# One gating product instead of two, rows of two batches side by side, and part of the experts' outputs loaded before the last stage

## The chip, the cores and the metric

The kernel runs on one core of one Trainium2 chip. The metric is the device time of one execution in microseconds (us); lower is better. In the text PE is TensorE, PEld its weight loads, DVE VectorE, ACT ScalarE, POOL GpSimd and SP SyncE, which here issues nearly all DMAs. Every weight load and matmul whose operands are plain float32 appears twice in the trace: the 256 matmuls of line 2086 stand there as 512.

## The reference

32 sequences of 256 tokens go through three steps; the width is 192. Cut to what matters here:

```python
h = tok(x)                                  # sin/cos of ranks of the kept tokens
h = h + attn(layernorm(h))                  # random-feature attention, 12 heads
# the last step, on groups of 64 tokens (batch b, group G):
xn = l2norm(x) * scale * gamma_in;  xg = xn.reshape(b, G, 64, d)
phi = l2norm(slots1) * scale                # 8 experts x 16 slots
logits1 = einsum('bGgd,esd->bGges', xg, phi)
disp1 = softmax(logits1, axis=2)            # over the 64 tokens
comb1 = softmax(logits1.reshape(b, G, g, 128), -1)     # over all 128 slots
slots = einsum('bGgd,bGges->bGesd', xg, disp1)
yn = l2norm(slots) * scale * gamma2
out2 = expert_mlp(yn)                       # per expert: inner mixing, GELU MLP, inner mixing
out = einsum('bGPd,bGgP->bGgd', out2, comb1)
h = h + out
```

## The kernel before

The program is four blocks, one after another, with a barrier between them: `encode`, `attend`, `experts`, `combine`. In each block every engine has its own list of instructions in a fixed order; semaphores tie them together. Batches are worked in pairs (16 pairs of two batches of 256 tokens); a pair has 512 tokens.

**encode** (0 to 73 us) makes the token features in four chunks of eight batches. PE broadcasts the ranks of one batch at a time into one of four PSUM banks (`ranks(c)`, line 235), and DVE (`count`, line 323) and ACT (line 406) count against them. After `ranks(0)` PE waits for all small weights (`s_w`) and folds `W_qkv` (lines 255 and 259); `ranks(1)` comes behind that.

**attend** (73 to 526 us) ends with the gates, one pair per iteration. For pair i PE turns the normalised rows (`XNT`, line 745), computes the logits with tokens on the partitions (`LOG`, line 756: 8 matmuls of 128 columns into bank 2) and once more with slots on the partitions (`LOGT`, line 764: 2 matmuls of 512 columns into bank 3). DVE subtracts the maximum over slots from the first (`comb`, lines 921 and 925) and the maximum over tokens from the second (`disp`, lines 930 and 936). PE turns both (`CT` line 770, `DT` line 776) into the same banks, ACT takes the exponentials (lines 1064 and 1070), PE forms the slots (`SLOTS`, line 794, two halves), DVE and ACT copy them out (945, 1076), ACT sums squares (1083), POOL takes the power (1170), and DVE scales (`yn_`, line 952). SP stores per pair, in this order: the combine gates (line 575), the slots (577), and two small copies of expert 0's slots (582, 583). ACT's exponential of pair i+2 waits until the gates of pair i are stored, since both use one buffer.

**experts** (526 to 1384 us) runs eight experts; the list `BOTH` interleaves the back half of expert k (`up`, `down`, `back`) with the front half of expert k+1. The last expert (`LAST`) has no front beside it. There SP also brings what the last block needs into `arena`: per pair of batches the residual rows (`h2_d`, line 1397) and the combine gates (`combT_d`, line 1398), one pair at every odd `up`, three at every odd `down`, until 16 are out. The expert's weights come through the same SP queue: `w1r` (lines 1381, 1383) is split by ACT (1868) and POOL (1993) before PE may use it. `back` (1646) writes the expert's outputs, which SP stores to `o2_d` (line 1447) with the 16 rows of each expert side by side: 128 rows of 1536 numbers per pair of batches.

**combine** (1384 to 1444.6 us): SP loads the 16 pairs of `o2_d` (line 2069), each row cut in eight pieces of 192 numbers, because the tile has a 193rd column of ones behind each piece. For each pair PE does 16 matmuls of 32 output rows by 193 columns (line 2086); the 193rd column is the sum of the gates. DVE takes its reciprocal (2101), then scales and adds to the residual in four instructions (2106), and ACT's queue stores the result (2113).

## Time and profile before

| | us |
|---|---|
| median of 3 runs | 1450.78 (1446.59 to 1453.72) |
| the profiled execution, its own time | 1446.46 |
| its span in the profile | 1444.6 |
| mean granted PE clock | 0.955 of full |

The span holds the instructions alone; the profiled execution's time is 1.9 us more. Its 40 slices are 36.1 us each. The profile's first part gives each engine's busy share, its second part the same by slice, and its fourth part follows the chain that ended last. A busy share is an average over the blocks: what an edit is worth has to be read from the block in which it lies.

### The profile page before, as it was taken

Reading aid. Unit: us, or ns where it says so; the run is one execution under the profiler, and the core shown is the slowest. Engines: PE = TensorE matmul, PEld = TensorE weight load, DVE = VectorE, ACT = ScalarE, POOL = GpSimd, SP = SyncE. Lnnn points to the kernel's source line nnn. Section 1 sums busy time; section 2 is a strip of 40 time slices with the busy share of each in tenths; the row PEclk is TensorE's granted clock in tenths of the full one; section 3 lists DMA queues with packets and bytes.
Section 4 is the critical chain, followed back from the end, with each engine's and each line's share of the span. In section 5 each row is a group of like instructions: output and inputs, shape, how many; then the busy total and the mean of one; then the engine's idle time right before and its main releaser. Section 6 shows DMA issues by size and latency. Waiting matters only on the chain. (4 is left out here: it accounts for less than half of the span.)

```text
span 1444.6 us, 27578 instructions
## 1 busy us (share of the span) xinstructions
PE 1289.8 (89%) x9688; PEld 1068.3 (74%) x9688; DVE 932.9 (65%) x1863; ACT 733.1 (51%) x1536; POOL 501.5 (35%) x431
## 2 busy tenths in 40 slices
PE   3399999999799987899999999999999999998745
PEld 2266666666477766788888898898888888897633
DVE  7728888888868867547556556565566475562234
ACT  5376666666257754645544545546455455443100
POOL 2613555555532232332332422523323323322100
PEclk8589999999899999999999999999999999999967
DMA  2000000000035560432624626326226336236789
GB/s 45 0 2 24 23 24 23 24 23 18 18 106 165 165 183 19 121 89 82 188 75 118 169 68 166 120 73 188 80 84 192 85 84 189 75 114 203 237 266 306
DMA packets 169002, 152.92 MB, mean 106 GB/s; under 512 B 26960, under 2 KB 163440, under 8 KB 168912
## 3 DMA queue, kind: packets, MB, share of 16 engines
q1 hardware_dynamic: 164560, 145.45, 35.0%
q10 hardware_dynamic: 4352, 6.29, 1.2%
q8 instruction: 54, 0.88, 0.3%
q14 instruction: 36, 0.29, 0.1%
HBM read 95.07 MB, written 41.94 MB: 95 GB/s over the span
## 5 line engine op out<-in xcount | busy, mean ns | idle before, releaser
L1993 POOL TENSOR_TENSOR x_w1l<-x_w1r,x_w1h 128x1024 fp32r<-128x1024 f32 x64 | 152.5, 2383 | 246.5 <-ACT x_w1h L1868 246.5
L1939 ACT ACTIVATE x_gl<-pair,x_b1T 128x512 f32<-128x512 f32 x128 | 88.0, 687 | 235.5 <-PE pair L1612 235.4
L1792 DVE SCALAR_TENSOR_TENSOR x_av<-pair,x_b1T,x_gl 128x512 f32<-128x512 f32 x128 | 95.9, 749 | 153.7 <-ACT x_gl L1939 153.0
L1628 PE MATMUL pair<-x_w2r,x_av 128*128 128x192 f32 x1024 | 177.9, 327 | 6.9 <-DVE x_av L1792 6.3
L1628 PEld LDWEIGHTS pair<-x_w2r,x_av 128*128 128x128 f32 x1024 | 166.6, 190 | 9.5 <-DVE x_av L1792 8.0
L1608 PE MATMUL pair<-x_sAh,x_w1h 128*128 128x512 f32 x256 | 111.5, 435 | 10.0 <-POOL x_w1l L1993 7.3
L1609 PE MATMUL pair<-x_sAl,x_w1h 128*128 128x512 f32 x256 | 101.3, 396 | 0.0
L1610 PE MATMUL pair<-x_sAh,x_w1l 128*128 128x512 f32 x256 | 101.1, 395 | 0.0
L1611 PE MATMUL pair<-x_sB,x_w1h 128*128 128x512 f32 x256 | 100.9, 394 | 0.0
L1612 PE MATMUL pair<-x_sB,x_w1l 128*128 128x512 f32 x256 | 100.7, 393 | 0.0
L869 DVE RECIPROCAL a_rden<-a_den 128x256 f32<-128x256 f32 (+1 forms) x32 | 81.5, 2547 | 3.5 <-ACT a_den L1024 3.2
L1692 DVE TENSOR_REDUCE arena<-arena 128x128 f32<-128x512 f32 x64 | 67.4, 1094 | 13.0 <-ACT arena L1872 13.0
L1570 PE MATMUL pair<-arena 128*128 128x128 f32 x512 | 66.3, 278 | 7.4 <-ACT arena L1916 7.4
L2022 POOL TENSOR_TENSOR x_exd<-x_exd,x_rzi 128x512 f32<-128x512 f32 x32 | 33.3, 1040 | 113.9 <-DVE x_rzi L1763 113.9
L1570 PEld LDWEIGHTS pair<-arena 128*128 128x128 f32 x512 | 62.0, 192 | 10.5 <-ACT arena L1916 9.8
L980 ACT ACTIVATE a_fs<-pair,cst 128x1024 f32<-128x1024 f32 x48 | 53.4, 1112 | 28.0 <-PE pair L617 28.0
L1868 ACT ACTIVATE x_w1h<-x_w1r 128x1024 fp32r<-128x1024 f32 x64 | 67.2, 1049 | 0.0
L1531 PE MATMUL pair<-arena 128*128 128x128 f32 x512 | 64.1, 280 | 1.3 <-issue 1.3
L1148 POOL TENSOR_SCALAR a_xc<-a_h,a_mv,a_f 128x192 f32<-128x192 f32 x64 | 63.6, 1008 | 1.7
L1608 PEld LDWEIGHTS pair<-x_sAh,x_w1h 128*128 128x128 f32 x256 | 48.5, 189 | 20.6 <-POOL x_w1l L1993 7.4
L1531 PEld LDWEIGHTS pair<-arena 128*128 128x128 f32 x512 | 61.6, 196 | 2.7 <-issue 2.0
L2016 POOL TENSOR_TENSOR x_s_sr<-x_s_sv,half 128x4 f32<-128x4 f32 x32 | 32.2, 1007 | 89.4 <-DVE x_s_sv L1701 88.7
(244 smaller groups left out, 3161.4 us busy)
## 6 DMA issues: line engine op xcount, KB each, us to landing
x_w1r<-in_L_ffn_w SPq DMA_DIRECT2D x64, 256.0 KB, 3.2
x_w1r<-in_L_ffn_w SPq DMA_DIRECT2D x128, 128.0 KB, 3.0
yn_d<-a_qp SPq DMA_DIRECT2D x16, 768.0 KB, 3.3
x_w2r<-in_L_ffn_w SPq DMA_DIRECT2D x32, 384.0 KB, 3.3
x_oS<-x_os SPq DMA_DIRECT2D x128, 96.0 KB, 2.2
c_o2b<-o_d SPq DMA_DIRECT2D x16, 768.0 KB, 11.4
arena<-yn_d SPq DMA_DIRECT2D x14, 768.0 KB, 7.9
h_d<-a_h SPq DMA_DIRECT2D x16, 384.0 KB, 2.5
```

Source lines behind the costliest of these rows:

```text
L869: v.reciprocal(rden[:, cols], den[:, cols]).then_inc(o_rcp, 1)
L1531: ins = mm(bank[5][:, j * P:(j + 1) * P], ykT[:, c, t * P:(t + 1) * P], seT[:, c, t, :], start=c == 0, stop=c == 1)
L1570: ins = mm(bank[slots2_bank(k, i)][:, j * P:(j + 1) * P], yk[:, 4 * q + j, c * P:(c + 1) * P], dm[:, 4 * q + j, :], start=True, stop=True)
L1608: mm(out, wh[:, 0, c, cols], sAh[:, e, :], start=True, stop=False)
L1609: mm(out, wh[:, 0, c, cols], sAl[:, e, :], start=False, stop=False)
L1610: mm(out, wl[:, 0, c, cols], sAh[:, e, :], start=False, stop=False)
L1611: mm(out, wh[:, 1, c, cols], sB[:, e, :], start=False, stop=False)
L1612: ins = mm(out, wl[:, 1, c, cols], sB[:, e, :], start=False, stop=True)
L1628: ins = mm(out, av[:, (NHC * e + h) % (NHC + 2), cols], w2r[e % 2][:, h, :], start=h == 0, stop=h == NHC - 1)
L1792: v.scalar_tensor_tensor(av[:, n % (NHC + 2), :], bank[n % 2][:, :], b1T[:, c:c + 1], gl[n % 2][:, :], ALU.add, ALU.mult).then_inc(u_act, 1)
L1939: f_(gl[n % 2][:, :], bank[2 + n % 2][:, :], ACT.Gelu_apprx_tanh, bias=b1T[:, c:c + 1]).then_inc(u_gl, 1)
L1993: p.tensor_tensor(w1l[j % 2][:, :, :, :].rearrange("p a c n -> p (a c n)"), w1r[j % 2][:, :, :, :].rearrange("p a c n -> p (a c n)"), w1h[ ...
```

## The change

The change has six parts.

1. In `encode` PE does `ranks(1)` ahead of the wait for the weights and the fold.
2. In the gates `LOG` is gone. ACT copies `LOGT`'s result from PSUM to SBUF (`raw_`), PE turns the copy (`LT`, four transposes) into bank 2 for `comb`, and `disp` reads the copy instead of PSUM. The order of all engines in the iteration changes with it: `disp` now precedes `comb`, and both exponentials of a pair precede the squares.
3. `h2_d` and `combT_d` hold the rows of two batches side by side: a partition's row of a store or load is one piece of 3072 and 2048 bytes, where it was two of 1536 and 1024.
4. `wsh`, `wsl`, `mh`, `ml`, `sAh`, `sAl`, `sB` lie in one tile, `homes`. In the last expert SP loads into it the rows 0 to 111 (experts 0 to 6) of six pairs (twelve batches) of `o2_d` (`load_early`); the loads of `h2_d` and `combT_d` go two pairs at an odd `up`, and so end earlier.
5. `combine` loads only rows 112 to 127 of those six pairs, and whole rows of 6144 bytes of the other ten.
6. The column of ones is gone. 64 matmuls with one column each, ahead of everything else, sum the gates into bank 7, and DVE takes one reciprocal of all 64 columns.

```diff
         ranks(0)
+        ranks(1)
...
-    h2_d = nc.dram_tensor("h2_d", (NB, P, R, D), F32).ap()
-    combT_d = nc.dram_tensor("combT_d", (NB, P, S), F32).ap()
+    h2_d = nc.dram_tensor("h2_d", (NB // 2, P, 2, R, D), F32).ap()
+    combT_d = nc.dram_tensor("combT_d", (NB // 2, P, 2, S), F32).ap()
...
-        def LOG(i):
+        def LOGT(i):
             pe.wait_ge(t_ev, i + 1)
-            if i == 0:
-                pe.wait_ge(q_exp, NC_ * NI)
-            else:
-                pe.wait_ge(c_exp, i)
-            for t in range(4):
-                for c in two:
-                    ins = mm(bank[2][:, t * P:(t + 1) * P], xnT[i % 2][:, (4 * c + t) * P:(4 * c + t + 1) * P],
-                             phiT[:, c, :], start=c == 0, stop=c == 1)
-            ins.then_inc(l_mm, 1)
-
-        def LOGT(i):
             if i:
                 pe.wait_ge(d_exp, i)
+            else:
+                pe.wait_ge(q_exp, NC_ * NI)
             for c in two:
                 ins = mm(bank[3], phiT[:, c, :], xnT[i % 2][:, 512 * c:512 * c + 512], start=c == 0, stop=c == 1)
             ins.then_inc(lT_mm, 1)
 
+        def LT(i):
+            pe.wait_ge(l_ev, i + 1)
+            if i:
+                pe.wait_ge(c_exp, i)
+            for t in range(4):
+                ins = tr(bank[2][:, t * P:(t + 1) * P], lraw[i % 2][:, t * P:(t + 1) * P], ident)
+            ins.then_inc(l_mm, 1)
...
+        def raw_(i):
+            act.wait_ge(lT_mm, i + 1)
+            if i < 2:
+                act.wait_ge(y_h2, 2 * NI - 2 + 2 * i)
+            else:
+                act.wait_ge(l_mm, i - 1)
+                act.wait_ge(g_sub, 2 * i - 3)
+            f(lraw[i % 2], bank[3], ACT.Copy).then_inc(l_ev, 1)
...
+            if i:
+                ss_(i - 1, 0)
+            if i + 1 < NI:
+                raw_(i + 1)
+            if i:
+                ss_(i - 1, 1)
             if i + 2 < NI:
                 xnT_(i + 2)
-            if i + 1 < NI:
-                comb(i + 1)
             copy_(i)
             if i + 1 < NI:
                 disp(i + 1)
-            ss_(i, 0)
-            ss_(i, 1)
+                comb(i + 1)
+        ss_(NI - 1, 0)
+        ss_(NI - 1, 1)
 
     @block.gpsimd
...
+EARLY_AT = {("up", 11): (0,), ("up", 13): (1,), ("up", 15): (2, 3), ("down", 7): (4, 5)}
...
+        def load_early(n):
+
+            if n == 0:
+                for i in range(4):
+                    sp.wait_ge(s_o2[i], 16 * 2 * (NE - 1))
+            if n == 2:
+                sp.wait_ge(u_mm, 16 * NE)
+            rows = slice(0, (NE - 1) * NS)
+            sp.dma_start(early_outputs(g["homes"])[rows, n, :, :].rearrange("p q d -> p (q d)"),
+                         g["o2_d"].rearrange("t e s b q d -> t (e s) (b q d)")[n, rows]).then_inc(g["late"], 16)
...
-                    for n in range(late, min(late + (1 if name == "up" else 3), NB // 2)):
+                    for n in range(late, min(late + (2 if name == "up" else 3), NB // 2)):
                         load_late(n)
                         late = n + 1
+                elif f is None:
+                    for n in EARLY_AT.get((name, i), ()):
+                        load_early(n)
...
-                sp.dma_start(o2[:, n, :, 0:D], g["o2_d"].rearrange("t e s b q d -> t (e s) (b q) d")[n]).then_inc(done, 16)
+                rows = slice((NE - 1) * NS if n < EARLY else 0, P)
+                sp.dma_start(o2[n][rows, :, :].rearrange("p q d -> p (q d)"),
+                             g["o2_d"].rearrange("t e s b q d -> t (e s) (b q d)")[n, rows]).then_inc(done, 16)
...
-        pe.wait_ge(g["late"], 32 * NP)
+        pe.wait_ge(g["late"], 32 * NP + 16 * EARLY)
         for n in range(NP):
+            for b in two:
+                for r in two:
+                    at = (n * 2 + b) * R + r
+                    ins = nc.tensor.matmul(bank[7][:, at:at + 1], cT[:, 2 * n + b, r * P:(r + 1) * P], ones[:, :],
+                                           start=True, stop=True)
+        ins.then_inc(c_mm, 1)
+        for n in range(NP):
+            if n == 3:
+                pe.wait_ge(c_rz, 2)
...
-        v.memset(o2[:, :, :, D], 1.0).then_inc(c_rz, 1)
+        v.memset(ones[:, :], 1.0).then_inc(c_rz, 1)
+        dve.wait_ge(c_mm, 1)
+        v.reciprocal(rz[:, :, :, :].rearrange("p n b r -> p (n b r)"), bank[7][:, 0:Z]).then_inc(c_rz, 1)
+        dve.wait_ge(c_rz, 2)
         dve.wait_ge(g["late"], 32 * NP)
         for n in range(NP):
-            w = n % 4
-            t = pair[w][:, :].rearrange("p (b x) -> p b x", b=2)[:, :, 0:R * XW].rearrange("p b (r d) -> p b r d", r=R)
-            dve.wait_ge(c_mm, n + 1)
-            if n >= 4:
-                dve.wait_ge(c_ev, n - 3)
-            v.reciprocal(rz[:, w, :, :], t[:, :, :, D]).then_inc(c_rz, 1)
-            dve.wait_ge(c_rz, n + 2)
+            t = pair[n % 4][:, :].rearrange("p (b x) -> p b x", b=2)[:, :, 0:R * D].rearrange("p b (r d) -> p b r d", r=R)
+            dve.wait_ge(c_mm, n + 2)
...
```

What PE issues in the gates, in one iteration in the middle (`a_hb` is the tile that holds the copy of the logits, `a_fs` the turned rows, `a_xn` the normalised rows; counts are before the doubling of float32). Before:

```order
L756 MATMUL pair<-phiT,a_fs 128x128 x8
L745 MATMUL pair<-cst,a_xn 96x128 x8
L764 MATMUL pair<-a_fs,phiT 128x512 x2
L794 MATMUL pair<-a_xn,a_qp 128x193 x8
L770 MATMUL pair<-cst,a_qp 128x128 x4
L794 MATMUL pair<-a_xn,a_qp 128x193 x8
L776 MATMUL pair<-cst,a_qp 128x128 x4
```

And the same iteration now:

```order
L762 MATMUL pair<-a_fs,phiT 128x512 x2
L752 MATMUL pair<-cst,a_xn 96x128 x8
L770 MATMUL pair<-cst,a_hb 128x128 x4
L800 MATMUL pair<-a_xn,a_qp 128x193 x16
L782 MATMUL pair<-cst,a_qp 128x128 x4
L776 MATMUL pair<-cst,a_qp 128x128 x4
```

The eight matmuls of `LOG` are replaced by four transposes of `a_hb`, and both turns of the subtracted logits now stand behind the two halves of `SLOTS`.

ACT in the same place (`a_qp` the exponentials, `a_ssq` the squares). Before, one iteration:

```order
L1058 ACTIVATE a_fs<-pair 96x1024
L1064 ACTIVATE a_qp<-pair 128x512
L1076 ACTIVATE arena<-pair 128x772
L1070 ACTIVATE a_qp<-pair 128x512
L1083 ACTIVATE arena,a_ssq<-arena 128x193 x4
```

And now:

```order
L1087 ACTIVATE arena<-pair 128x772
L1081 ACTIVATE a_qp<-pair 128x512
L1075 ACTIVATE a_qp<-pair 128x512
L1094 ACTIVATE arena,a_ssq<-arena 128x193 x4
L1069 ACTIVATE a_hb<-pair 128x512
```

The exponential that waits for a stored buffer (line 1064, now 1075) stood ahead of the copy of the slots; it now stands ahead of the first four squares, and behind those comes the copy of the next pair's logits (1069).

PE at the start of `combine`, before:

```order
L1646 MATMUL pair<-x_oS,x_cmT 128x192 x16
L126 UNCONDITIONAL_BRANCH
L2071 UNCONDITIONAL_BRANCH
L2086 MATMUL pair<-c_o2b,arena 32x193 x256
L128 UNCONDITIONAL_BRANCH
```

And now:

```order
L1691 MATMUL pair<-x_oS,x_cmT 128x192 x16
L131 UNCONDITIONAL_BRANCH
L2121 UNCONDITIONAL_BRANCH
L2129 MATMUL pair<-c_ones,arena 128x1 x64
L2145 MATMUL pair<-homes,arena 32x192 x96
L2145 MATMUL pair<-c_o2b,arena 32x192 x160
L133 UNCONDITIONAL_BRANCH
```

64 matmuls with a full 128 by 128 stationary operand and one moving column stand ahead of the 256 that were there.

## Rows read from the trace of the kernel before

**Rows 1.** The page: busy us, share and instructions; and the chain that ended last.

```profile
PE 1289.8 (89%) x9688; PEld 1068.3 (74%) x9688; DVE 932.9 (65%) x1863; ACT 733.1 (51%) x1536; POOL 501.5 (35%) x431
...
SPq 2%; DMA 1%; PE 0%; DVE 0%; issue 0%; DVEq 0%
```

**Rows 2.** Timeline, PE and DVE in `combine`: start us, us, engine, line.

```profile
1389.25 2.80 PE L2086 MATMUL pair<-c_o2b,arena 128*32 128x193 f32 x32 [8.79 <-DMA c_o2b<-o_d]
...
1411.61 6.98 PE L2086 MATMUL pair<-c_o2b,arena 128*32 128x193 f32 x96 [10.08 <-DMA c_o2b<-o_d]
...
1418.86 4.13 PE L2086 MATMUL pair<-c_o2b,arena 128*32 128x193 f32 x96 [0.26 <-DMA c_o2b<-o_d]
...
1420.66 1.39 DVE L2106 SCALAR_TENSOR_TENSOR arena<-pair,c_rzb,arena 128x192 f32<-128x192 f32 x4
...
1422.17 1.40 DVE L2106 SCALAR_TENSOR_TENSOR arena<-pair,c_rzb,arena 128x192 f32<-128x192 f32 x4
...
1440.27 1.39 DVE L2106 SCALAR_TENSOR_TENSOR arena<-pair,c_rzb,arena 128x192 f32<-128x192 f32 x4
```

**Rows 3.** Stretches: us, busy of five engines, clock, DMA share, GB/s.

```profile
1330.00:1335.00 5.00, 5.00 (x28) 4.53 (x27) 1.00 (x2) 1.63 (x2) 1.14 (x1) 1.00 1.07 360
...
1387.00:1391.00 4.00, 1.75 (x24) 1.30 (x28) 0.00 (x0) 0.00 (x0) 0.00 (x0) 0.50 1.10 338
...
1425.00:1430.00 5.00, 2.82 (x64) 1.98 (x64) 2.50 (x10) 0.00 (x0) 0.00 (x0) 1.00 1.08 390
...
1383.00:1384.00 1.00, 0.00 (x0) 0.00 (x0) 0.00 (x0) 0.00 (x0) 0.00 (x0) 0.67 0.00 0
...
1397.00:1398.00 1.00, 1.00 (x32) 0.67 (x24) 0.96 (x4) 0.00 (x0) 0.00 (x0) 1.00 1.11 328
```

**Rows 4.** Groups by line: a weight load, and two reciprocals by form.

```profile
L1570 PEld LDWEIGHTS pair<-arena 128*128 128x128 f32 x512 | 62.0, 192 | 10.5 <-ACT arena L1916 9.8
...
L869 DVE RECIPROCAL a_rden<-a_den 128x256 f32<-128x256 f32 x16 | 28.0, 1752 | 3.5 <-ACT a_den L1024 3.2
...
L2101 DVE RECIPROCAL c_rzb<-pair 128x4 f32<-128x4 f32 x16 | 2.9, 179 | 32.2 <-PE pair L2086 32.1
```

**Rows 5.** Timeline, the last expert: its weights, `back` on PE, SP's first load of `combine`.

```profile
1336.92 1.26 SPq L1383 DMA_DIRECT2D x_w1r<-in_L_ffn_w  x2
...
1349.27 1.05 ACT L1868 ACTIVATE x_w1h<-x_w1r 128x1024 fp32r<-128x1024 f32 x1
...
1373.57 6.88 PE L1646 MATMUL pair<-x_oS,x_cmT 128*128 128x192 f32 x32 [4.89 <-DMA x_oS<-x_os]
...
1383.95 12.38 SPq L2069 DMA_DIRECT2D c_o2b<-o_d  x7
```

**Rows 6.** Timeline, one period of the gates (with SP's issues for it).

```profile
463.01 0.35 SPq L577 DMA_DIRECT2D yn_d<-a_qp  x1
...
465.29 0.62 SPq L575 DMA_DIRECT2D combT_d<-a_qp  x1
...
465.38 0.69 DVE L925 TENSOR_TENSOR a_qp<-pair,a_mx 128x512 f32<-128x512 f32 x1
...
468.98 0.60 ACT L1064 ACTIVATE a_qp<-pair 128x512 f32<-128x512 f32 x1 [1.70 <-DMA combT_d<-a_qp]
...
469.86 1.87 PEld L756 LDWEIGHTS pair<-phiT,a_fs 96*128 96x128 f32 x16
...
471.95 0.69 DVE L921 TENSOR_REDUCE a_mx<-pair 128x4 f32<-128x512 f32 x1 [0.79 <-PE pair L756]
...
472.68 0.69 DVE L925 TENSOR_TENSOR a_qp<-pair,a_mx 128x512 f32<-128x512 f32 x1
```

**Rows 7.** Timeline, `encode`, PE and DVE around the fold.

```profile
17.67 2.93 PE L255 MATMUL pair<-e_wraw,cst 96*128 96x384 f32 x4 [1.71 <-DMA arena<-in_L_ffn_gamma]
...
22.15 0.48 DVE L323 TENSOR_SCALAR_CACHE_REDUCE e_junk<-pair,e_kk 128x256 f32<-128x256 f32 x1 [2.69 <-PE pair L235]
...
28.60 0.48 DVE L323 TENSOR_SCALAR_CACHE_REDUCE e_junk<-pair,e_kk 128x256 f32<-128x256 f32 x1
```

More of the change, by code:

```diff
@@ L34 @@
 ARENA = NB * (R * D + S)
+EARLY = 6
+PAIR = 2 * GQ * D
+FRONT_HOMES = 2 * (2 * E2 * D) + 4 * (2 * P)
+HOMES = FRONT_HOMES + 3 * E2 * NG * M2
 TWO_PI = 2.0 * np.pi
@@ L261, in _ @@
         ins.then_inc(s_wf, 1)
-        ranks(1)
         ranks(2)
@@ L525, in attend @@
     sqj = [kpf[:, 2 * SW + XW * j:2 * SW + XW * (j + 1)] for j in range(2 * GQ - 1)] + [kvT[:, 0, 0:XW]]
+    lraw = [t[:, :, :, :].rearrange("p b r d -> p (b r d)")[:, 0:4 * P] for t in hb]
     xnT = [fs[i][0:F, :, :, :].rearrange("p r a n -> p (r a n)") for i in two]
@@ L773, in DT @@
         def DT(i):
-            pe.wait_ge(d_sub, i + 1)
+            pe.wait_ge(g_sub, 2 * i + 1)
             for t in range(4):
@@ L798, in _ @@
         XNT(0)
-        LOG(0)
         LOGT(0)
         XNT(1)
+        LT(0)
+        DT(0)
         CT(0)
-        DT(0)
         for i in range(NI):
             if i + 1 < NI:
-                LOG(i + 1)
+                LOGT(i + 1)
             if i + 2 < NI:
@@ L816, in _ @@
                 DT(i + 1)
+                CT(i + 1)
         pe.wait_ge(t_ev, NI)
@@ L954, in yn_ @@
             ins.then_inc(sl_y, 1)
+        disp(0)
         comb(0)
-        disp(0)
         for i in range(NI):
             if i + 1 < NI:
+                disp(i + 1)
                 comb(i + 1)
@@ L962, in _ @@
                 yn_(i - 1, 0)
-            if i + 1 < NI:
-                disp(i + 1)
-            if i:
                 yn_(i - 1, 1)
@@ L1086, in _ @@
         xnT_(0)
+        raw_(0)
         xnT_(1)
+        disp(0)
         comb(0)
-        disp(0)
         for i in range(NI):
+            if i:
[4 more added lines that the diff above has]
+                ss_(i - 1, 1)
             if i + 2 < NI:
                 xnT_(i + 2)
-            if i + 1 < NI:
-                comb(i + 1)
             copy_(i)
@@ L1227, in late_views, with early_outputs @@
             arena[:, NB * R * D:ARENA].rearrange("p (b s) -> p b s", b=NB))
+def early_outputs(homes):
+    return homes[:, 0:EARLY * PAIR].bitcast(F32).rearrange("p (n q x) -> p n q x", n=EARLY, q=2 * GQ)
 def experts(nc, ctx, sem, sb, bank, g):
@@ L1256, in experts, with until_early @@
     mT = front(P, 1, 2, ROWS)[:, 0]
-    wsh, wsl = (sb(n, [P, 2, E2 * D], F32R) for n in ("wsh", "wsl"))
-    mh = [sb(f"mh{i}", [P, 2, P], F32R) for i in two]
-    ml = [sb(f"ml{i}", [P, 2, P], F32R) for i in two]
+    in_homes = [0]
+    def until_early(b, c):
+        in_homes[0] += b * c
+        return g["homes"][:, in_homes[0] - b * c:in_homes[0]].rearrange("p (b c) -> p b c", b=b)
+    wsh, wsl = (until_early(2, E2 * D) for _ in two)
+    mh = [until_early(2, P) for i in two]
+    ml = [until_early(2, P) for i in two]
+    assert in_homes[0] == FRONT_HOMES and EARLY * PAIR <= HOMES and 2 * PAIR <= FRONT_HOMES
     s_ss = sb("s_ss", [P, E2])
@@ L1276, in experts @@
     sqj = dm.rearrange("p t n -> p (t n)")[:, TE * P - E2 * D:].rearrange("p (e d) -> p e d", e=E2)
-    sAh = sb("sAh", [P, E2, ROWS], F32R)
-    sAl = sb("sAl", [P, E2, ROWS], F32R)
-    sB = sb("sB", [P, E2, ROWS], F32R)
+    sAh, sAl, sB = (until_early(E2, ROWS) for _ in range(3))
     w1r = [sb(f"w1r{i}", [P, 2, 2, UC]) for i in two]
@@ L2051, in combine @@
     NP = NB // 2
-    XW = D + 1
-    LOADS = (0, 1, 3, 5, 8, 11, 13, 15, NP)
+    LOADS = (0, 3, EARLY, 8, 10, 12, 14, 15, NP)
     STORED = 16 * 2 * NE
-    o2 = sb("o2b", [P, NP, 2 * GQ, XW])
-    rz = sb("rzb", [P, 4, 2, R])
+    early = early_outputs(g["homes"])
+    o2b = sb("o2b", [P, NP - EARLY, 2 * GQ, D])
+    o2 = [early[:, n] for n in range(EARLY)] + [o2b[:, n] for n in range(NP - EARLY)]
+    ones = sb("ones", [P, 1])
+    rz = sb("rzb", [P, NP, 2, R])
+    Z = 4 * NP
     h2, cT = late_views(g["arena"])
@@ L2085, in _ @@
                         c = r * P + 32 * q
-                        ins = nc.tensor.matmul(bank[2 * (n % 4) + b][32 * q:32 * q + 32, r * XW:(r + 1) * XW],
-                                               cT[:, 2 * n + b, c:c + 32], o2[:, n, GQ * b + q, :], start=True, stop=True)
+                        ins = nc.tensor.matmul(bank[2 * (n % 4) + b][32 * q:32 * q + 32, r * D:(r + 1) * D],
+                                               cT[:, 2 * n + b, c:c + 32], o2[n][:, GQ * b + q, :], start=True, stop=True)
             ins.then_inc(c_mm, 1)
@@ L2105, in _ @@
                     row = h2[:, 2 * n + b, r, :]
-                    ins = v.scalar_tensor_tensor(row, t[:, b, r, 0:D], rz[:, w, b, r:r + 1], row, ALU.mult, ALU.add)
+                    ins = v.scalar_tensor_tensor(row, t[:, b, r, :], rz[:, n, b, r:r + 1], row, ALU.mult, ALU.add)
             ins.then_inc(c_ev, 1)
```

34 lines of the change are left out of this document (17 added, 17 removed).

## The prediction

> **What bounds the kernel now.** I read the page first. PE is busy for 89% of the span, yet the chain that ended last lies wholly in the last block and is SP and DMA [rows 1]. So the question is not what PE's work costs in general, but what ends last in the three places that the change touches. I then took the timeline of `combine`, the stretches with DMA rates, and the timeline of one gate iteration and of `encode`.
>
> `combine` is bound by transfers. SP's first load is issued at 1383.95 [rows 5], PE first works at 1389.25 after 8.79 us of idle and later stands still again for 10.08 and 4.69 us (the first two of these idles are in [rows 2]), each time for a load. The DMA share is 1.08 to 1.10 throughout, at 338 GB/s while only loads run and 390 GB/s when stores are in flight as well [rows 3]. 12.58 MB come in and 6.29 MB go out. The last of DVE's four-instruction groups starts at 1440.27; it ends at 1441.67 and the span ends 2.9 us later.
>
> The gates are bound by PE. The period, from one subtraction (line 925) to the next, is 472.68 - 465.38 = 7.30 us [rows 6]. In it DVE has one gap, 0.79 us for `LOG`; ACT's wait for the stored gates (1.70 us) ends 0.3 us after the turn it also needs. PE has no gap longer than a wait for its own results.
>
> `encode` is bound by DVE and ACT, with one gap on DVE of 2.69 us, for `ranks(1)`, which stands behind the fold [rows 7].
>
> **The change part by part.** All times are against the profiled execution, 1446.46 us (span 1444.6 plus 1.9). That is 4.3 us below the median of the runs, and at their lowest; at the end I add the 4.3 us.
>
> *encode: -1.8 us.* `ranks(1)` no longer waits. DVE's `count(1)` started at 22.15 after 2.69 us of idle, so it starts at 19.5. Now the fold, 17.67 to 21.65 or 4.0 us, stands before `ranks(2)`. `ranks(1)` ends at about 22.3 (its last banks come free as DVE counts, 2.4 us for three batches), the fold at 26.4, and `count(2)` can start at about 26.8 instead of 28.60. What is left is 1.8 us. Bounds: 0, if later joins on POOL hide it, and 2.7, the whole gap.
>
> *Gates: -6.3 us.* PE loses `LOG` (1.87 us [rows 6]) and gains four transposes, about 0.45 us as one pair of turns takes in the same stretch; its period would be 5.9 us. That is more than can be had, since other loops end later:
> - DVE's own work in a period is 7.30 - 0.79 = 6.51 us. The inputs of `disp` now come from SBUF; I give that nothing (bounds 0 and 0.2).
> - ACT gains one copy of 128x512, 0.6 us like the exponential, on some 5.8 us.
> - The store loop. When DVE has finished the slots of pair j (time T), SP issues them, two small copies, and then the gates of j+1: 465.29 - 463.01 = 2.28 us. ACT could use the buffer at 468.98, another 3.69 us later [rows 6]. Before, that wait was beside PE's work. Now it stands ahead of the first four squares (1.4 us) and the copy of the logits, and `disp` waits for that copy. The loop: 2.28 + 3.69 + exponential 0.63 + squares 1.4 + copy 0.65, then `disp` 1.45, `comb` 1.45, and the slots' two scalings 1.4 each, = 14.3 us from T of pair j to T of pair j+2, or 7.15 per pair. The store is now 128 rows of 2048 bytes instead of 256 of 1024; I take 0.4 us off it: 6.95 per pair.
> So the period falls from 7.30 to 6.95: 15 x 0.35 = 5.2 us. The start of the stage has a `LOG` less ahead of the first slots, at half clock in part: -1.1. Sum -6.3. Bounds: 7.15 per pair (-3.4 in all) and DVE's 6.51 (-13).
>
> *Last expert: +0.7 us.* The pairs go two per `up`. w1's last piece is issued at 1336.92; ahead of it in the queue are some 4.2 MB issued from 1326 on, 12 us at 360 GB/s [rows 3], so it lands by about 1341, and ACT takes it at 1349.27 [rows 5]. The cover is 8 us; beyond it each us of lateness would cost one. Early loads are 4.13 MB. The first four end before the last `down`; the last two (1.38 MB, 4 us) are issued behind the last shuffle and run beside `back` (1373.57 to 1380.45) and its stores. Those stores keep the DMA engines half busy, and catch up; I take 0.7 us, bounds 0 and 3.
>
> *combine: -18.0 us.* In three steps.
> (a) The sums. 64 matmuls are 128 loads of 128x128 and 128 matmuls of one column. No row has one moving column. From above: each takes a whole weight load, 192 ns [rows 4]. From below: the matmuls of 32 output columns run at 4.13 us for 96 or 43 ns apiece [rows 2]. The nearest row has the same weights and 128 columns: 16 in 1.87 us, so (1.87 - 0.19)/15 = 112 ns [rows 6]. I take that: 128 x 0.112 = 14.3 us at full clock. The clock has fallen to half at 1383.3 and in `combine` came back some 3 to 6 us after PE resumed (the stretch at 1397 is the first at full [rows 3]); 4 us at half cost 2 more. From 1384.2 the sums run to 1400.5. Before, PE idled for the first 5 us of this; the other 11 are new on the path.
> (b) The pairs. The reciprocal of 64 columns is 0.179 + 60 x (1752 - 179)/252 ns = 0.55 us [rows 4], beside PE's first pair (32 x 0.043 = 1.4). DVE's group per pair was 1.51 us with its reciprocal [rows 2], 1.34 without. First group at 1401.9, 16 x 1.34 = 21.4, last store 2.9: 1426.2.
> (c) The transfers. 8.45 MB come in now (12.58 less 4.13). At 338 GB/s from 1385.8 to the first store at 1403.3, 5.9 MB are in; the other 2.55 MB and 6.29 MB of stores at 390 GB/s end at 1426.0. So both ends meet at 1426, which is 18.4 before 1444.6; for waits of one on the other I take 0.4.
> Row 112 to 127 loads go to 16 partitions only; nothing in the trace shows such a load of this size, bounds 1.8 us for all six (full rate) and 24 (each as slow as the small copies in the gates, whose landing is about 4 us). They are covered by the sums up to 16 us.
>
> On row length the Trainium skill has a rule that speaks against a gain. In the trace the rate of loads with rows of 768 bytes is 338 GB/s, and with rows of 1536 and 1024 bytes beside weights it is 360 [rows 3]. The Trainium skill (DMA: Bandwidth & Descriptors, Specifications) says that from 512 bytes per descriptor up a transfer runs at line rate; by it the 6144-byte rows buy nothing. By the rule step (c) is 8.45 MB at 338 GB/s, as above; by the trend of the rows it is 8.45 MB at 360 or more, 1.5 us earlier, and the sums hide that either way.
>
> Sum: -1.8 - 6.3 + 0.7 - 18.0 = -25.4. 1446.46 - 25.4 = 1421.1; plus 4.3 is **1425.4 us** for the median.
>
> **The rivals.**
> - *Half clock throughout the sums.* A one-column matmul may not bring the clock back. For: the clock is at 0.50 when they start. Against: PE is as busy as in the rows where it came back. The sums then take 128 x 0.224 = 28.7 us, to 1412.9; the first pairs at half clock (2.3 us each: 6.98 us for three [rows 2]) add 2.5; the end is 1412.9 + 1.4 + 2.5 + 21.4 + 2.9 = 1441. `combine` gives 3.5 instead of 18: 1440.
> - *The store loop does not hold.* If the gates' store lands 1 us sooner, DVE's 6.51 sets the period: 15 x 0.44 = 6.6 more, 1419. For: the wait before was only 0.3 us past the turn. Against: two small copies and 768 KB of slots stand ahead of it.
> - *Sixteen partitions are slow.* The six small loads take 24 us, the ten others another 23: loads end at 1431, and the last pairs' stores at about 1437. `combine` gives 7.5: 1436.
> - *Slower.* Each of the sums' 128 steps takes a whole weight load at half clock, 2 x 192 = 384 ns: 49 us, to 1433.4. The same 1.4 + 2.5 + 21.4 + 2.9 behind it end at 1461.6, 17 later than before; with the rest (-7.4) the kernel is about 10 us slower: 1460. It turns slower by 0.5% when a step takes over about 0.37 us. For: PE may not overlap a weight load with so short a matmul. Against: in every dense group loads overlap.
>
> **How the numbers follow.** About 0.5% (7.2 us) is what a measurement of this kernel can tell from no change. Forecast 0.62, half clock 0.14, store loop free 0.12, slow sixteen partitions 0.08, slower 0.04. The forecast's own bounds are 1418 to 1433. The range takes in the store loop's and most of the half-clock case: 1415 to 1440. Faster by over 0.5% is all but the last case, less a share of the half-clock case that may end above 1443 through a slower last expert: 0.88; within 0.5%: 0.08; slower 0.04.
>
> **What would show it.** Sums: one block of 128 matmuls of one column of about 16 us at the start of `combine`, with the clock at full in its second half. After it DVE's groups follow at 1.34 us without a wait for a load. Gates: a period near 6.95, DVE idle 0.4 us for the copy of the logits, ACT's exponential (1075) waiting for the gates' store. `encode`: `count(2)` at about 26.8. Last expert: no wait of ACT for w1. The forecast is wrong if PE waits for loads in `combine` after the third pair, if the period is 7.3, or if a step of the sums takes under 60 or over 200 ns.

## The result, and the profile after

The changed kernel takes 1440.18 us (median; 1437.15 to 1443.66) beside 1449.17 us for the kernel before on the same chips, a ratio of 0.9943 with an interval of 0.9931 to 0.9954. It is faster, by 9 us, where 25 were forecast; the forecast was 1425.4 and the range ended at 1440. The profiled execution took 1439.65 us, its span is 1437.5 (before: 1444.6). The table takes both spans apart at the same points of the program. Its gains add up to 7.1 us and not to 9: the profiled execution of the kernel before lay 2.7 us below its median, that of the changed kernel 0.5. One of the ten executions of the kernel with the sums among the products, further down, took 1718.5 us at a mean granted clock of 0.81, and its ratio leaves that one out.

| stretch | before | after | gain | forecast |
|---|---|---|---|---|
| `encode`, to the first product of `attend` | 73.44 | 72.39 | 1.05 | 1.8 |
| to the first turn of `experts` | 529.92 | 523.93 | 4.94 | 6.3 |
| experts, to the last w1 split before the last expert | 1292.96 | 1288.67 | -1.7 | 0 |
| last expert and `back`, to `combine`'s first load | 1383.95 | 1382.88 | -3.2 | -0.7 |
| `combine`, to the end of the span | 1444.6 | 1437.5 | 6.0 | 18.0 |

The second and third column are the end of the stretch, in us from the span's start. Of the 18.3 us that the table misses of the forecast, 12.0 are `combine`'s.

The page of the changed kernel, busy time and the chain that ended last, in the columns of [rows 1]:

```profile
PE 1298.4 (90%) x9624; PEld 1072.6 (75%) x9624; DVE 929.1 (65%) x1848; ACT 741.8 (52%) x1552; POOL 501.4 (35%) x431
...
PE 2%; DVE 1%; DVEq 0%; issue 0%
PE pair L2129 2%; DVE arena L2163 1%; PE pair L2145 0%; DVEq L133 0%; DVE c_ones L2152 0%
```

In [rows 1] this chain was SP and DMA. Now the page names no transfer in it: it is PE's sums (line 2129) and then DVE's groups (line 2163). PE's busy time rose by 8.6 us although the trace has 64 matmul records fewer. The timeline of `combine`, beside [rows 2] and the last of [rows 5] (start us, us, engine, line):

```profile
1382.88 2.66 SPq L2118 DMA_DIRECT2D homes<-o_d  x6
...
1383.07 27.07 PE L2129 MATMUL pair<-c_ones,arena 128*128 128x1 f32 x128 [3.67 <-DVE c_ones L2152]
...
1410.08 10.03 PE L2145 MATMUL pair<-homes,arena 128*32 128x192 f32 x192
...
1413.03 1.39 DVE L2163 SCALAR_TENSOR_TENSOR arena<-pair,c_rzb,arena 128x192 f32<-128x192 f32 x4 [2.29 <-PE pair L2145]
...
1414.98 19.59 DVE L2163 SCALAR_TENSOR_TENSOR arena<-pair,c_rzb,arena 128x192 f32<-128x192 f32 x60 [0.56 <-PE pair L2145]
```

A step is one weight load and one matmul. The sums take 27.07 us for 128 steps, 211 ns each. After them nothing waits for a load, and fifteen groups of DVE follow at 19.59 / 15 = 1.31 us. The stretches, in the columns of [rows 3]:

```profile
1384.00:1390.00 6.00, 6.00 (x30) 6.00 (x30) 0.00 (x0) 0.00 (x0) 0.00 (x0) 0.50 0.97 157
1390.00:1408.00 18.00, 18.00 (x86) 18.00 (x86) 0.00 (x0) 0.00 (x0) 0.00 (x0) 0.50 1.01 414
...
1416.00:1432.00 16.00, 16.00 (x404) 11.86 (x396) 16.00 (x51) 0.00 (x0) 0.00 (x0) 1.00 0.81 292
```

PE is busy without a gap. Its granted clock is at full for the first half microsecond of the sums, then it falls to 0.50 of full, 1.2 GHz, and stays there to the last sum. It is at 1.00 (2.4 GHz) again from 1416, after the products of 192 columns had begun at 1410.08. The loads run at 157 GB/s in the first six microseconds, while the six loads into 16 partitions are under way (they land one after another from 1385.75 to 1390.62), and then at 414 GB/s. The last load lands at 1409.22, 0.9 us before the last sum ends.

The gates, one long period, beside [rows 6]:

```profile
445.32 0.95 DVE L950 COPY arena<-pair 128x772 f32<-128x772 f32 x1
...
445.43 0.34 SPq L584 DMA_DIRECT2D yn_d<-a_qp  x1
...
447.70 0.63 SPq L582 DMA_DIRECT2D combT_d<-a_qp  x1
...
452.02 0.60 ACT L1075 ACTIVATE a_qp<-pair 128x512 f32<-128x512 f32 x1 [1.46 <-DMA combT_d<-a_qp]
...
452.03 0.95 DVE L950 COPY a_fs<-pair 128x772 f32<-128x772 f32 x1
454.51 0.75 DVE L936 TENSOR_REDUCE a_md<-a_hb 128x4 f32<-128x256 f32 x2 [1.53 <-ACT a_hb L1069]
```

DVE's copies come at 445.32, 452.03 and 459.93: periods of 6.71 and 7.90 us, mostly in turn. In the long ones ACT's exponential waits for the stored gates, and DVE then waits 1.53 us for ACT's copy of the logits. The second and the fifteenth of DVE's sixteen copies, before and after:

```profile
419.18 0.96 DVE L945 COPY arena<-pair 128x772 f32<-128x772 f32 x1
...
514.99 0.96 DVE L945 COPY a_fs<-pair 128x772 f32<-128x772 f32 x1
```

```profile
416.36 0.95 DVE L950 COPY arena<-pair 128x772 f32<-128x772 f32 x1
...
510.32 0.95 DVE L950 COPY a_fs<-pair 128x772 f32<-128x772 f32 x1
```

Between them lie thirteen periods: 95.81 us before, a mean of 7.37, and 93.96 after, a mean of 7.23. So of the 4.94 us of this stretch only 1.9 come from these thirteen periods. 1.8 are there by the second copy, 1.1 come in the last period (6.61 before, 5.50 after) and 0.2 behind it.

In `encode`, beside [rows 7], the gap of 2.69 us is gone and one of 1.33 us has come further on:

```profile
19.43 0.48 DVE L328 TENSOR_SCALAR_CACHE_REDUCE e_junk<-pair,e_kk 128x256 f32<-128x256 f32 x1
...
27.55 0.48 DVE L328 TENSOR_SCALAR_CACHE_REDUCE e_junk<-pair,e_kk 128x256 f32<-128x256 f32 x1 [1.33 <-PE pair L240]
```

### The profile page after: what moved, and what is told of

It reads as the page before. It is cut to its first block and busy times, and to the rows that moved or that the text cites. A ratio compares the mean times of both kernels' runs of the same rounds, so it can differ in the third digit from the quotient of the medians.

```text
span 1437.5 us, 27480 instructions
## 1 busy us (share of the span) xinstructions
PE 1298.4 (90%) x9624; PEld 1072.6 (75%) x9624; DVE 929.1 (65%) x1848; ACT 741.8 (52%) x1552; POOL 501.4 (35%) x431
## 3 DMA queue, kind: packets, MB, share of 16 engines
q10 hardware_dynamic: 4352, 6.29, 1.2%
## 5 line engine op out<-in xcount | busy, mean ns | idle before, releaser
L1653 PE MATMUL pair<-homes,x_w1h 128*128 128x512 f32 x256 | 112.3, 439 | 9.0 <-POOL x_w1l L2038 6.6
L1654 PE MATMUL pair<-homes,x_w1h 128*128 128x512 f32 x256 | 102.4, 400 | 0.0
L1656 PE MATMUL pair<-homes,x_w1h 128*128 128x512 f32 x256 | 101.9, 398 | 0.0
L1655 PE MATMUL pair<-homes,x_w1l 128*128 128x512 f32 x256 | 101.9, 398 | 0.0
L1657 PE MATMUL pair<-homes,x_w1l 128*128 128x512 f32 x256 | 101.6, 397 | 0.0
L1820 DVE TENSOR_TENSOR homes<-pair,homes 128x512 fp32r<-128x512 f32 x64 | 44.3, 693 | 44.1 <-ACT homes L1967 42.9
L1615 PEld LDWEIGHTS pair<-arena 128*128 128x128 f32 x512 | 62.0, 191 | 10.5 <-ACT arena L1961 9.8
L1653 PEld LDWEIGHTS pair<-homes,x_w1h 128*128 128x128 f32 x256 | 48.4, 189 | 19.7 <-POOL x_w1l L2038 7.1
```

Of the source, the lines that this page charges most:

```text
L1615: ins = mm(bank[slots2_bank(k, i)][:, j * P:(j + 1) * P], yk[:, 4 * q + j, c * P:(c + 1) * P], dm[:, 4 * q + j, :], start=True, stop=True)
L1653: mm(out, wh[:, 0, c, cols], sAh[:, e, :], start=True, stop=False)
L1654: mm(out, wh[:, 0, c, cols], sAl[:, e, :], start=False, stop=False)
L1655: mm(out, wl[:, 0, c, cols], sAh[:, e, :], start=False, stop=False)
L1656: mm(out, wh[:, 1, c, cols], sB[:, e, :], start=False, stop=False)
L1657: ins = mm(out, wl[:, 1, c, cols], sB[:, e, :], start=False, stop=True)
```

## The experiments

My theory A after this: the sums leave PE's clock at half because their matmuls move one column each, and that is most of the missing 12 us. Rival B: the sums cost what a weight load costs, at any clock. Rival C: the sums only cover a transfer bound that would hold `combine` anyway. Ratios are against the kernel before, timed beside each kernel on the same chip. The kernels ran on different chips, so a difference between two of them is taken between their ratios, times 1449 us. Lengths of `combine` are from one profiled execution each. The code cuts are shortened.

### Wide sums: 128 columns instead of one

```diff
-    ones = sb("ones", [P, 1])
+    ones = sb("ones", [P, 128])
-    ins = nc.tensor.matmul(bank[7][:, at:at + 1], ...)
+    ins = nc.tensor.matmul(bank[7][:, at:at + 128], ...)
```

> The changed kernel with 128 moving columns instead of one in each of the 64 sums (the extra columns are overwritten or never read). Theory A, that work with one moving column leaves TensorE's clock at half: the clock comes back a few us into the sums, which then take 16 to 19 us instead of 27.1, and the kernel is about 9 us faster than the changed one, ratio to before near 0.988. Rival B, that a step takes 0.21 us because the 128-column weight load does, at any clock: the sums stay at 27 us or grow, and the ratio stays at 0.994 or is worse.

Measured: 1427.28 us, ratio 0.9872 (0.9852 to 0.9891), 10.3 us below the changed kernel. Timeline and stretches of its `combine`:

```profile
1378.49 17.09 PE L2129 MATMUL pair<-c_ones,arena 128*128 128x128 f32 x128 [4.33 <-DVE c_ones L2152]
...
1379.00:1383.00 4.00, 4.00 (x21) 4.00 (x20) 0.00 (x0) 0.00 (x0) 0.00 (x0) 0.50 0.96 148
1386.00:1394.00 8.00, 8.00 (x74) 8.00 (x74) 0.00 (x0) 0.00 (x0) 0.00 (x0) 1.00 1.02 417
```

The same 128 steps move 128 times as many columns and take 17.09 us instead of 27.07. Some 5 us pass at half clock, where 21 steps fall on 4 us as in the changed kernel; then the clock is at 1.00 and 74 fall on 8 us, about 107 ns each. PE's busy share was 1.00 in both kernels, and so was PEld's. So the moving columns don't set the length of a step, but with 128 of them the clock came back and with one it did not. Theory A holds, and B falls: at full clock a step takes half the time. `combine` falls from 54.6 to 43.7 us.

It is not the chance of one execution. The block with one column stands in two more kernels below (without early loads, first line; with the store ahead, 26.78 us), the block with 128 in four more, at 16.05 to 16.19 us (both edits together, second line):

```profile
1378.53 27.45 PE L2129 MATMUL pair<-c_ones,arena 128*128 128x1 f32 x128 [3.70 <-DVE c_ones L2152]
...
1375.73 16.19 PE L2135 MATMUL pair<-c_ones,arena 128*128 128x128 f32 x128 [3.65 <-DVE c_ones L2158]
```

Why the clock treats the two blocks differently no run shows.

### Sums among the products

```diff
+    for b in two:
+        for r in two:
+            nc.tensor.matmul(bank[2 * (n % 4) + b][:, R * D + r:R * D + r + 1], cT[...], ones[:, :], ...)
     (the pair's 16 products)
+    v.reciprocal(rz[:, n, :, :], s)          # per pair; the block of sums in front is gone
```

> The changed kernel with the four sums of a pair of batches directly ahead of that pair's 16 matmuls, and one small reciprocal per pair. Theory A (clock): among wide matmuls the clock comes back, a pair costs TensorE 1.3 + 8 x 0.11 = 2.2 us, the stage is 16 x 2.2 + 4 us long and ends about 11 us earlier than in the changed kernel, ratio near 0.987. Rival B (a step costs 0.21 us always): a pair costs 3.0 us, 48 us in all, as long as the changed kernel's 27 + 22, ratio near 0.994.

Measured: 1437.99 us, ratio 0.9944 (0.9921 to 0.9966). From the first pairs at full clock on, one pair's rows are these:

```profile
1397.94 1.51 PE L2140 MATMUL pair<-homes,arena 128*32 128x192 f32 x32
...
1399.38 1.05 PE L2134 MATMUL pair<-c_ones,arena 128*128 128x1 f32 x8
...
1396.00:1428.00 32.00, 32.00 (x543) 25.16 (x536) 20.52 (x66) 0.00 (x0) 0.00 (x0) 1.00 0.77 299
```

The clock came back only at about 1394.8, 9.5 us after PE's first sum. From then on sums of one column among products of 192 run at full clock, eight steps in about 1 us, and the clock stays at 1.00 for 32 us. That speaks for A again, and against B, by which eight steps would take 1.7 us. The time is still no better than the changed kernel's: PE now does sums and products of a pair in turn, 2.42 us per pair, where DVE needs 1.31, and the first pair is held until the first load lands. The block in front had used that wait. My number for A, 0.987, was wrong by this; the clock was right. That the ratio is the 0.994 named for B is a coincidence.

### No sums at all

The reciprocals are a constant and the block of sums is left out, so this kernel does less than the reference asks.

> The changed kernel without the 64 sums; a constant stands in place of the reciprocals, so the division by the sum of the gates is left out. It shows what ends the stage when the sums do not. Theory A: the sums are on the path by all but the first few us. The stage of 54.6 us shrinks to about 38, by VectorE's 16 x 1.34 us and by transfers (8.45 MB in, 6.29 MB out at some 420 GB/s is 35 us). Rival C, that the small loads into sixteen partitions are what the stage waits for behind the sums: it shrinks by less than 8 us.

Measured: 1429.52 us in one execution. Its `combine` takes 42.9 us, and now PE waits for loads:

```profile
1384.51 2.66 SPq L2118 DMA_DIRECT2D homes<-o_d  x6
...
1389.29 10.58 PE L2136 MATMUL pair<-homes,arena 128*32 128x192 f32 x192 [8.13 <-DMA homes<-o_d]
...
1410.23 4.11 PE L2136 MATMUL pair<-c_o2b,arena 128*32 128x192 f32 x96 [1.93 <-DMA c_o2b<-o_d]
```

Transfers hold this stage at 42.9 us, where I had expected 38: DMA stays at a share of 1.02 to 1.04 up to 1418, and the last result's store is issued at 1420.22 and lands 6.7 us later, where in the changed kernel it takes 2.5. So there is a transfer bound, as C says, but not one that explains the 54.6 us: the stage shrank by 11.7 us and not by less than 8. With wide sums it is 0.8 us longer, which is little between two single executions. Of the 54.6 us of the changed kernel, 10.9 are the slow sums (54.6 less the 43.7 with wide ones). The stage I forecast (42.6) lies near both.

### No early loads, with sums of one column

```diff
-EARLY_AT = {("up", 11): (0,), ("up", 13): (1,), ("up", 15): (2, 3), ("down", 7): (4, 5)}
+EARLY_AT = {}
-                rows = slice((NE - 1) * NS if n < EARLY else 0, P)
+                rows = slice(0, P)
```

> The changed kernel without the early loads of seven experts' outputs; the last stage loads all 16 pairs whole. Theory D: with 27 us of sums ahead, the loads are covered either way (12.58 MB at 420 GB/s is 30 us), and the early loads even delay the end of the last expert, so this is 0 to 2 us faster than the changed kernel, ratio 0.993. Rival E: the early loads carry the gain of the last stage, and without them it is 5 to 10 us slower, ratio 1.000.

Measured: 1438.52 us, ratio 0.995 (0.9931 to 0.9969), the same as with them. `combine` takes 56.0 us against 54.6. The ratio lies nearer Theory D's 0.993 than Rival E's 1.000. I concluded that early loads bring nothing, and asked the next kernel.

### No early loads, with wide sums

The two edits above together.

> The sums with 128 moving columns as in the run before, and no outputs loaded during the last expert: all sixteen are loaded whole in combine. Theory D (the early loads buy nothing that the sums don't hide, and now and then hold up the last expert's own loads): sixteen whole loads at about 415 GB/s are 12.6 MB, so they end some 32 us after the first issue; pair n is wanted 17.3 + 1.34 n us after it and is there after 3 + 1.9 n, so no pair waits (15: 37.4 against 31.5). The stage stays at 43.5 to 44.5 us, and the whole within 2 us of the run with early loads: 1425 to 1429, ratio 0.985 to 0.988. Rival (the early loads carry part of the gain): transfers that last 5.4 us longer collide with the stores of the results, the last pairs wait, and the time is 1431 or more, ratio 0.990.

Measured: 1435.18 us, ratio 0.991 (0.9874 to 0.9945). Theory D falls: without early loads the wide sums give 5.8 us, with them 10.3. `combine` takes 50.4 us against 43.7:

```profile
1382.71 3.07 SPq L2118 DMA_DIRECT2D homes<-o_d  x6
...
1418.13 4.10 PE L2145 MATMUL pair<-c_o2b,arena 128*32 128x192 f32 x94 [0.98 <-issue]
1419.69 3.99 DVE L2163 SCALAR_TENSOR_TENSOR arena<-pair,c_rzb,arena 128x192 f32<-128x192 f32 x12 [1.11 <-PE pair L2145]
```

The results' stores, 384 KB each, with the median time to landing, here and in the kernel with wide sums and early loads:

```profile
out<-arena ACTq DMA_DIRECT2D x16, 384.0 KB, 9.2
```

```profile
out<-arena ACTq DMA_DIRECT2D x16, 384.0 KB, 4.5
```

My sum for D had only the loads in it. The results' 6.29 MB go out over the same DMA engines, and the last load lands only at 1419.66. DVE is hardly late: its last group ends 41.0 us after the first load is issued, against 40.1 with early loads. But behind that the stores are still queued: they land one per microsecond, the last at 1432.65, 6.9 us after its issue. What the early loads save, 4.13 MB at 415 GB/s or 10 us, less the slow loads into 16 partitions (six microseconds at 157 GB/s move what 415 would in 2.3, so 3.7 us), is by this estimate 6.3 us; 6.7 were measured. The slow sums had hidden all but 1.4 of it.

### Rows of 768 bytes, sums apart

The kernel before, with the sums in a block of 128 wide steps ahead of the products and one reciprocal of all of them, as in part 6 of the change; its loads stay.

```diff
+    for n, b, r: nc.tensor.matmul(bank[7][:, at:at + 128], cT[...], ones[:, :], ...)
-    bank[...][..., r * XW:(r + 1) * XW], ..., o2[:, n, GQ * b + q, :]
+    bank[...][..., r * D:(r + 1) * D], ..., o2[:, n, GQ * b + q, 0:D]
```

> The kernel before with the sums apart from the sixteen products of a pair, in 128 matmuls of 128 moving columns ahead of the first pair, as in the first of these runs; the loads of the experts' outputs stay as they were, rows of 768 bytes each into a tile of 193 columns. Theory L (the length of a row sets the speed): the loads alone move 330 to 345 GB/s while the sums run, against 412 to 424 with rows of 6144 bytes; 12.6 MB take 37 us, the last lands 41 us after the first issue, and the stage takes 47 to 49 us of the 60.7: 1437 us, ratio 0.992. Rival M (rows of 768 bytes are as fast, and the lower rate of the kernel before came of something else, as the results' stores in between): over 400 GB/s while nothing else moves, a stage of 44 us, 1433 us, ratio 0.989.

Measured: 1448.96 us, ratio 1.0006 (0.998 to 1.0031): no gain. While the loads alone move, beside the same stretch of the kernel with wide sums, no early loads and rows of 6144 bytes (second row):

```profile
1392.00:1404.00 12.00, 12.00 (x106) 12.00 (x106) 0.00 (x0) 0.00 (x0) 0.00 (x0) 0.97 1.11 332
```

```profile
1386.00:1396.00 10.00, 10.00 (x88) 10.00 (x87) 0.00 (x0) 0.00 (x0) 0.00 (x0) 0.96 1.02 420
```

Theory L holds on the speed and fails on the stage, which takes 58.4 us and not 48, and so on the time. Once results go out, PE stands still for a load:

```profile
1426.13 8.75 PE L2097 MATMUL pair<-c_o2b,arena 128*32 128x192 f32 x160 [10.12 <-DMA c_o2b<-o_d]
```

The four kernels make a ladder for `combine` with sums that don't hold the clock down: 60.6 before, 58.4 with the sums apart, 50.4 with whole rows, 43.7 with early loads. The changed kernel has all three and gives 10.9 of it back. Where a stage was profiled in two kernels that share it, its lengths agree: 54.6 in the changed kernel and in the one with the store ahead, 43.7 and 43.6 with wide sums.

### The gates alone

The kernel before with part 2 of the change and nothing else.

> The kernel before with the gating logits computed once (the change of the second loop of attention alone; memory layouts, homes, loads and combine as before). Theory G: this part carries the lead of 5.0 us that the changed kernel gained between the start of attention and the first expert, and nothing downstream eats it: 1444.2 us, ratio 0.9965. Rival (it is given back in the experts, whose first tiles start as the weights arrive): under 2 us remain, ratio 0.999. The copies of VectorE should lie 6.7 and 7.8 us apart in turn, as in the changed kernel.

Measured: 1442.13 us, ratio 0.995 (0.9936 to 0.9964). The experts start at 525.28 instead of 529.92, 4.6 us earlier; DVE's copies stand 6.70 and 7.7 to 8.0 us apart, mostly in turn. By the ratios this part alone gives 7.2 us of the change's 8.3, a little more than Theory G's 5; what it gives beyond the 4.6 us of the start is not explained. So the other five parts together add about 1 us, within the noise of the two ratios: what `combine` gains, 6.0 us in the table, is nearly given back in the experts (-1.7 and -3.2).

### The gates' store ahead of the slots

In words, SP's list for pair i:

```diff
-            sp.wait_ge(c_exp, i + 1);  store combT of pair i
+            store combT of pair i + 1          # pair 0's once, ahead of the loop
             sp.wait_ge(sl_y, 2 * i + 2);  store the slots of pair i
```

> The changed kernel with one edit: SyncE issues the store of combT of batch pair i+1 ahead of the slot means of pair i, not behind them. Theory S (ScalarE's exp waits for the store of two iterations before, which is queued behind the means of the iteration before it: every second period is 7.8 instead of 6.7 us): the waits of 1.46 us for combT go, all periods are 6.70, 15 periods give 15 x (7.26 - 6.70) = 8 us: 1432 us, ratio against the kernel before 0.988. Rival T (another wait stands behind it: VectorE for the raw logits, or the stores of the means): the period stays at 7.1 or above and the whole gives under 2 us, 1438 or more, ratio 0.993.

Measured: 1435.10 us, ratio 0.9908 (0.9874 to 0.9942), 5.1 us below the changed kernel. Three of DVE's copies; from the second (417.54) to the fifteenth (504.73) all stand 6.70 to 6.72 us apart:

```profile
444.37 0.95 DVE L956 COPY arena<-pair 128x772 f32<-128x772 f32 x1
451.07 0.95 DVE L956 COPY a_fs<-pair 128x772 f32<-128x772 f32 x1
457.79 0.95 DVE L956 COPY arena<-pair 128x772 f32<-128x772 f32 x1
```

ACT has no wait for the store left, and the experts start at 518.13, 5.8 us earlier. Theory S holds in kind; its size was 8. The thirteen periods give 93.96 - 87.19 = 6.8 us, and the second copy stands 1.2 us later in this execution. The thirteen periods themselves vary where the loop is left as it was: 91.9 us in the kernel with wide sums.

### Both: wide sums and the store ahead

> The changed kernel with two edits at once: the 128 moving columns in each sum, and the store of combT issued ahead of the slot means. If the two gains are of different parts and add up: 1427.3 us of the first less the 5.1 us of the second, 1422 us, ratio 0.982. If the earlier start of the experts is given back where their loads crowd, 1426 or more, ratio 0.985.

Measured in five rounds: 1422.65 us, ratio 0.9831 (0.9808 to 0.9855). The gains add up: 10.3 and 5.1 us apart, 16.2 together. This version beats both kernels, the one before by 25 us and the changed one by 16 us.

### Early loads behind the last rows of x_oS

In two executions the last `back` waited longer than the 4.89 us of [rows 5]: 10.82 us in the kernel without sums, 9.12 in the one with the store ahead. The stretch before that wait in the kernel without sums, and the wait:

```profile
1352.00:1372.00 20.00, 8.96 (x46) 7.40 (x44) 2.62 (x4) 1.38 (x2) 0.00 (x0) 0.88 1.05 215
...
1373.99 7.17 PE L1691 MATMUL pair<-x_oS,x_cmT 128*128 128x192 f32 x32 [10.82 <-DMA x_oS<-x_os]
```

The DMA share is 1.05 and yet only 215 GB/s move, with early loads into 112 partitions and small rows in flight. The rows of `x_oS` issued from 1340 on take 8.2 us to land there (median), 2.8 in the changed kernel's profile.

```diff
-EARLY_AT = {("up", 11): (0,), ("up", 13): (1,), ("up", 15): (2, 3), ("down", 7): (4, 5)}
+EARLY_AT = {("up", 11): (0,), ("up", 13): (1,), ("down", 7): (2, 3, 4, 5)}
```

> As the run before it, with the early loads of pairs 2 and 3 issued after the last expert's last rows of x_oS, together with those of pairs 4 and 5, instead of ahead of them. Theory Q (the rows of x_oS queue behind early loads that move only 200 to 250 GB/s, so that the last back pass waits 9 to 11 us instead of 4.9 in some executions): the wait is 4.9 us in the trace, and the times are lower by 1 to 4 us and spread less: 1419 to 1421, ratio 0.980. Rival (four early loads on one heap then collide with the stores of the last pass, whose landing releases combine): nothing gained or 1 to 3 us lost.

Measured in five rounds: 1424.17 us, ratio 0.9839 (0.9819 to 0.986): no gain over 1422.65. The wait is 4.92 us as the theory said. But the kernel without this edit had waited only 5.77 us in its own profile, not 9 to 11, so the trace tests the theory little: `back` starts at 1360.71 instead of 1364.06, and 2.5 of these 3.35 us stood already at the last w1 split. The rival's part comes true: the stores of the last pass take 8.2 us to land instead of 2.4, and `combine` starts at 1376.47 instead of 1375.41. The wait on one side of `back` is shorter and on the other side a longer one has come.

## Why the prediction was wrong, point by point

**combine, step (a): wrong, and it decides.** The step of 112 ns was right at full clock (107 measured with wide sums). What failed is "4 us at half cost 2 more": the clock stayed at half for all but the first half microsecond of the 27.07 us, and a step cost 211 ns, over the 200 that I had named as a sign of being wrong. I had argued that PE was as busy as in the rows where its clock had come back [rows 2, 3]. It was busier; but those rows move 193 columns per matmul, and these move one. The "3 to 6 us" were also read short: counted from PE's first product at 1389.25 [rows 2] the clock took over 7 us, with a pause of 1.95 us among them. With wide sums, where the clock came back after some 5 us, the stage takes 43.7 us, near the 42.6 of steps (a) and (b). The rival "half clock throughout the sums" had the mechanism: 28.7 us for the sums (27.07 measured). That its 1440 met the 1440.2 measured is partly luck: it gave `combine` -3.5 where -6.0 came, and the experts took back 4.9 us where it had 0.7. Its chance of 0.14 was too low: the forecast took a cost per step from a row with 128 columns, and expected the clock of wide matmuls for narrow ones.

**Step (b): right.** No wait for the sums' reciprocal, groups of 1.31 to 1.35 us; the first pair was late by 1.5 us more, at half clock.

**Step (c): right in what it bounds, and its size partly by luck.** The stage without sums takes 42.9 us, and my two ends met at 1426 - 1383.95 = 42. Inside it two sizes were off against each other: whole rows run at 414 and not 338 GB/s, and the six small loads take about 6 us at 157 GB/s instead of 1.8 at full rate. The rival "sixteen partitions are slow" (24 us) was far too dear; they cost some 4 us and the sums cover them.

The rule weighed there is not borne out. Rows of 768 bytes move 332 GB/s, rows of 6144 bytes 420, in the same place with PE doing the same. By the Trainium skill (DMA: Bandwidth & Descriptors, Specifications) both are above the 512 bytes from which a transfer is at line rate and would be equal. The measurement decides: a quarter more speed, and `combine` 8.0 us shorter where the sums don't cover it (58.4 to 50.4). The two tiles differ in one more thing, the 193rd column between the short rows, and SP took 42.46 us to issue the sixteen loads of short rows, against 14.4 with whole rows; no run separated these from the length.

**Gates: mechanism right, one term mis-sized, and the gain in other places.** The loop that I added up ran as written, and from the slots' store to the gates' store 2.27 us passed (2.28 forecast). The term that failed is the landing: from the gates' store at 447.70 to the exponential at 452.02 are 4.32 us, where I had 3.69 less 0.4 for the longer rows. The longer rows bought nothing: the median landing of these stores is 3.6 us in both kernels. So the loop is 14.6 us for two pairs and not 13.9. It shows as 6.7 and 7.9, since the wait falls mostly on one of the two buffers. Gain 4.9 instead of 6.3. That these are so close is luck: the periods gave 0.14 us each in thirteen of them, where 0.35 were forecast, and the start and the end of the stage gave 3.1, where 1.1 were. My 7.30 was also a single period; the mean before was 7.37, as a few take 7.6 to 8.1. Part 2 with the store ahead, 6.70 per pair, is close to the 6.51 of the rival "the store loop does not hold".

**encode: right in kind.** DVE's gap is gone at 19.43 (19.5 forecast), and `count(2)` starts at 27.55 instead of 26.8: the fold begins at 22.71 and not at 22.3, and `ranks(2)` stands behind it. 1.05 instead of 1.8 us.

**Last expert: +3.2 instead of +0.7, cause not settled.** ACT never waited for w1, as forecast. Two pieces of the loss are PE's clock. In the changed kernel's profile a stretch of `up` ran at half, 0.63 us for a matmul that takes 0.39:

```profile
1342.10 0.50 PE L1653 MATMUL pair<-homes,x_w1h 128*128 128x512 f32 x1 [1.81 <-POOL x_w1l L2038]
...
1343.61 0.63 PE L1657 MATMUL pair<-homes,x_w1l 128*128 128x512 f32 x1
```

It makes one interval between w1 splits 8.29 instead of 6.76 us, and `back` took 8.06 us instead of the 6.88 of [rows 5]. The same idle of 1.81 us stands in the run with wide sums, where the clock stayed at full and the intervals of this kind were 6.76; the kernel before has one such interval (8.30) itself. Counting from the eighth split from the end, the last stretch took 107.5 us in the kernel before, 108.8 with the gates alone, 110.8 changed, 107.0 with wide sums, 106.4 and 109.3 in the two kernels without early loads, and 112.5 and 111.5 in the two executions with a long wait for `x_oS`. So the early loads may cost something in some executions, up to 6 us, which the last experiment did not show, and the half clock up to 4.3 us (3.1 between the splits and 1.2 in `back`, changed against wide sums); how much of the changed kernel's 3.2 us is which is not settled.

**The middle experts: -1.7, not forecast, open.** Between the same two splits (the first at 571.54 before) the kernel before takes 721.4 us, the gates alone 720.8, the changed kernel 722.5; but the kernel with short rows, which has no `homes`, takes 723.5. A layout cost of `homes` is not shown, and neither is any other cause. The single profile before was 2.7 us below its median, so part of this and of the last expert's loss may be that.

## What to carry to other kernels

When a duration for a new instruction is read off the nearest row, read the clock of that row too, and ask what in the new stretch would bring the clock there: a long block of narrow matmuls ran at half clock for nearly its whole length while PE's busy share was full. Make such a block wide (128 moving columns cost no more per step than one) or mix it among wide products; here the first was the better one, since the block filled the wait for the first load. And where one edit hides another, test each with the cover taken away: the early loads looked worthless behind slow sums (1.4 us) and were worth 6.7 us behind fast ones.
